# Reordering the dense work of tiles 4 to 11 and the gate in a Mamba-plus-channel-mix layer

**Trace summary.** One profiled execution on the slowest core, in us unless ns is written; L12 is line 12 of the kernel. 1 busy time (PEld: TensorE's weight loads), 2 busy tenths in 40 slices (PEclk: granted clock), 3 DMA queues, 4 the chain that ended last, 5 costly groups with the idle time before them and its releaser, 6 DMA issues.

```text
span 3999.0 us, 52652 instructions; the slowest of 8 cores (3976.9 to 3999.0 us)
## 1 busy us (share of the span) xinstructions
PE 2656.2 (66%) x11520; PEld 1363.2 (34%) x11520; DVE 3377.5 (84%) x3336; ACT 2495.8 (62%) x4020; POOL 3456.2 (86%) x1551
## 2 busy tenths in 40 slices
PE   2545655777676775867666776767757776756767
PEld 0212222333333343433433333433433333422445
DVE  0388888989998999989998999989999899999921
ACT  1477765677656765577666766567656766566613
POOL 1399999899898998999898998999998998999910
PEclk7657756788778987788878986888977887867879
DMA  8555324122241225222341324222241222311223
GB/s 115 125 91 109 92 57 112 52 70 68 89 112 47 73 63 139 52 59 69 93 106 44 86 65 113 78 57 66 76 121 54 68 71 87 97 31 34 71 95 116
DMA packets 416232, 322.39 MB, mean 81 GB/s; under 512 B 310176, under 2 KB 335140, under 8 KB 407216
## 3 DMA queue, kind: packets, MB, share of 16 engines
q1 hardware_dynamic: 401536, 293.18, 26.3%
q0 software_dynamic: 14384, 25.83, 5.3%
HBM read 318.21 MB, written 42.75 MB: 90 GB/s over the span
## 4 chain that ended last, share of the span: by engine, by line
DVE 28%; issue 23%; POOL 18%; PE 15%; DMA 7%; ACT 7%; DVEq 1%; SPq 1%; POOLq 0%; ACTq 0%
DVE s_h L899 20%; POOL s_hb L1065 14%; PE p_d L462 11%; DVE s_bd L880 5%; POOL s_bp L1056 4%; PE p_Y L462 3%; DMA s_state<-s_h 2%; ACT p_a L636 2%; DMA s_cd<-cd_bf 2%; DVE s_stat L941 1%; DVEq L88 1%; DMA s_B<-xd_row 1%; PE p_d L533 1%; ACT s_xm L702 1%; DVE s_xm L919 1%
## 5 line engine op out<-in xcount | busy, mean ns | idle before, releaser
L1065 POOL TENSOR_TENSOR s_hb<-s_h,s_B 128x1024 fp32r<-128x1024 f32 x1024 | 2395.7, 2360 | 172.7 <-PE p_Y L462 112.5
L636 ACT ACTIVATE p_a<-s_dl,s_A 128x512 f32<-128x512 f32 x2048 | 1396.2, 686 | 833.2 <-DVE s_h L899 830.9
L899 DVE TENSOR_TENSOR_SCAN s_h<-p_a,s_state,s_bd 128x512 f32<-128x512 f32 x1152 | 1396.8, 1266 | 32.0 <-DVE s_bd L880 18.0
L462 PE MATMUL p_Y<-s_hb,s_identr 128*128 128x512 f32 x2048 | 915.8, 535 | 759.4 <-POOL s_hb L1065 758.1
L1056 POOL TENSOR_TENSOR s_bp<-s_dl,s_B 128x1024 f32<-128x1024 f32 x448 | 1059.5, 2365 | 119.9 <-DMA s_B<-xd_row 113.2
L899 DVE TENSOR_TENSOR_SCAN s_h<-p_a,s_state,s_bp 128x512 f32<-128x512 f32 x896 | 1083.2, 1264 | 74.0 <-POOL s_bp L1056 43.1
L880 DVE TENSOR_TENSOR s_bd<-p_dl,s_B 128x1024 f32<-128x1024 f32 x576 | 677.2, 1213 | 155.0 <-ACT p_dl L657 144.1
L462 PEld LDWEIGHTS p_Y<-s_hb,s_identr 128*128 128x128 f32 x2048 | 400.6, 232 | 1108.8 <-issue 1076.8
L462 PE MATMUL p_d<-s_xbf,s_wz 128*128 128x512 bf16 x1024 | 360.3, 462 | 31.3 <-DVE s_xm L919 26.2
L636 ACT ACT_TABLE_LOAD x128 | 164.2, 1283 | 279.8 <-DVE s_h L899 279.8
L462 PE MATMUL p_d<-s_xbf,s_win 128*128 128x512 bf16 x1024 | 273.4, 411 | 87.4 <-DMA s_win<-win_bf 61.1
(11 more groups left out here) (63 smaller groups left out, 1966.6 us busy)
## 6 DMA issues: line engine op xcount, KB each, us to landing
s_win<-win_bf SPq DMA_DIRECT2D x128, 256.0 KB, 4.9
s_wz<-win_bf SPq DMA_DIRECT2D x128, 256.0 KB, 2.8
s_B<-xd_row SPq DMA_DIRECT2D x64, 512.0 KB, 5.6
s_wb<-wout_bf SPq DMA_DIRECT2D x32, 1024.0 KB, 5.1
s_wk<-wk_bf SPq DMA_DIRECT2D x64, 512.0 KB, 4.4
s_wb<-wr_bf SPq DMA_DIRECT2D x32, 1024.0 KB, 5.3
s_cd<-cd_bf SPq DMA_DIRECT2D x128, 128.0 KB, 2.6
s_state<-s_h SPq DMA_DIRECT2D x1024, 1.0 KB, 1.9
```

Source lines behind the costliest of these rows:

```text
L462: return pe.matmul(out, lhsT, rhs, start=first, stop=last, skip_group_check=True)
L636: act.activation(p_a[(g * N + n) % 3][:], s_dl[g % 2][:], AF.Exp, scale=s_A[:, i:i + 1]).then_inc(a_exp, 1)
L899: dve.tensor_tensor_scan(out=h_of(g, p)[:, j, :], data0=p_a[(g * N + n) % 3][:], data1=b_of(g, p)[:, j, :], initial=s_state[:, i:i + 1], o ...
L1065: pool.tensor_tensor(out=s_hb[q % 2][:], in0=h_of(g, p)[:], in1=s_B[p][:], op=OP.mult).then_inc(g_hb, 1)
```

**Old kernel.**

| | before |
|---|---|
| median of 3 runs | 4004.47 us (4002.15 to 4019.09) |
| the profiled execution's own time | 4000.52 us |
| its span on the slowest core (core 7) | 3999.0 us |
| spans of the 8 cores | 3976.9 to 3999.0 us |
| granted TensorE clock, mean of a core | 0.793 to 0.81 |
| busy: VectorE (DVE) | 3377.5 us, 84% |
| busy: GpSimd (POOL) | 3456.2 us, 86% |
| busy: TensorE (PE) | 2656.2 us, 66% |
| busy: ScalarE (ACT) | 2495.8 us, 62% |

**Reference program.**

```python
u, z = split(x @ in_proj_w.T)                 # 2048 channels each
u = silu(causal_conv4(u, conv_w))
x_dbl = u @ x_proj_w.T                        # 17 columns: dt_in and B (16 states)
delta = softplus(dt_in * dt_w + dt_b)         # (tokens, 2048)
A = -exp(A_param)                             # (2048, 16)
h[t] = exp(A * delta[t]) * h[t-1] + delta[t] * B[t]      # (2048, 16)
y[t] = sum over states of h[t] * B[t]
y = (y + u * D_param) * silu(z)
x = layernorm(x + y @ out_w.T + out_b)
xr = mu_r * x + (1 - mu_r) * shifted(x);  xk = the same with mu_k
out = sigmoid(xr @ W_r.T) * (square(relu(xk @ W_k.T)) @ W_v.T)
x = layernorm(x + out)
```

**Patch.** The dense jobs of tiles 4 to 11 are listed in another order: the transposes of the chunk before (x1t) are in tiles 6 and 7 instead of 6, its key products (k) in tiles 8 to 11 instead of 7 to 10, and the input products (u) come first in tiles 5 to 7; ScalarE's copies and activations follow, and the copies of u of tiles 5 to 7 are made in the same tile. The loads of B for pair 1 and of x move. VectorE takes 5 pairs in tiles 5 to 12 and 4 in the others, instead of 5 in every odd tile; the total is the same. In tile 0 GpSimd makes its first two products after two of its multiplications by B. On VectorE, the gate of the tile before follows the product of pair 2 instead of preceding it, and the residual of the first half precedes pair 6's scans by one pair.

```diff
--- before.py
+++ after.py
@@ -36,31 +36,36 @@
 
 def dve_pairs(g):
 
-    return 4 + g % 2
+    return 5 if 5 <= g % KE <= 12 else 4
 
 
 def dve_before(g):
 
-    return 4 * g + g // 2
+    return 4 * g + 8 * (g // KE) + min(max(g % KE - 5, 0), 8)
 
 
 def jobs_of(c, m):
 
     jobs = []
+    if live(c + 1) and 5 <= m <= 7:
+        jobs += [("u", c + 1, 2 * m - 8), ("u", c + 1, 2 * m - 7)]
     if live(c - 1):
-        if 1 <= m <= 4:
+        if 1 <= m <= 3:
             jobs += [("out", c - 1, m - 1, 0), ("out", c - 1, m - 1, 1)]
-        if m == 6:
-            jobs += [("x1t", c - 1, k) for k in range(KD)]
-        if 7 <= m <= 10:
-            jobs += [("k", c - 1, 2 * m - 14), ("k", c - 1, 2 * m - 13)]
+        if m in (6, 7):
+            jobs += [("x1t", c - 1, k) for k in range(4 * m - 24, 4 * m - 20)]
+        if 8 <= m <= 11:
+            jobs += [("k", c - 1, 2 * m - 16), ("k", c - 1, 2 * m - 15)]
     if live(c + 1) and m == 12:
         jobs += [("xp", c + 1)]
     if live(c - 1) and m >= 12:
         jobs += [("r", c - 1, m - 12, 0), ("r", c - 1, m - 12, 1),
                  ("v", c - 1, m - 12, 0), ("v", c - 1, m - 12, 1)]
-    if live(c + 1) and 4 <= m <= 11:
-        jobs += [("u", c + 1, 2 * m - 8), ("u", c + 1, 2 * m - 7)]
+    for h in range(2):
+        if live(c - 1) and m == 4:
+            jobs += [("out", c - 1, 3, h)]
+        if live(c + 1) and (m == 4 or 8 <= m <= 11):
+            jobs += [("u", c + 1, 2 * m - 8 + h)]
     if 0 <= c * KE + m + 1 < TILES:
         jobs += [("z", c * KE + m + 1)]
     if live(c + 1) and 4 <= m <= 11:
@@ -369,6 +374,8 @@
             if m == KE - 1 and live(c + 1):
                 load_B(c + 1, 0)
             save(4)
+            if m == KE - 1 and live(c + 1):
+                load_B(c + 1, 1)
             if m == 12 and live(c + 1):
                 w.wait_ge(*readout("xp", c + 1))
                 w.wait_ge(d_xd, (c + 1) * 16)
@@ -381,8 +388,6 @@
                 sync.dma_start(out=s_dtin[:], in_=xd_row[(c + 1) % 2][0:1, :].partition_broadcast(128)
                                ).then_inc(d_dtin, 16)
             save(5)
-            if m == KE - 1 and live(c + 1):
-                load_B(c + 1, 1)
             save(6)
             if m == KE - 1 and live(c + 1):
                 load_B(c + 1, 2)
@@ -399,9 +404,9 @@
                     w.wait_ge(d_cast_o, 16 * 16)
                     w.wait_ge(d_wb, wb_v(c - 1, m) - 16)
                     sync.dma_start(out=s_wb[:], in_=wout_bf[m]).then_inc(d_wb, 16)
-                if 6 <= m <= 9:
+                if 7 <= m <= 10:
                     for i in range(2):
-                        kt = 2 * m - 12 + i
+                        kt = 2 * m - 14 + i
                         if kt >= 2:
                             w.wait_ge(*full("k", c - 1, kt - 2))
                         elif c >= 2:
@@ -780,12 +785,12 @@
 
             before = (c - 1, m - 13) if m >= 13 else (c - 2, 3) if m == 0 else (-1, 0)
             exp(0)
-            if ahead and 5 <= m <= 12:
+            if ahead and (m == 5 or 9 <= m <= 12):
                 u_copy(c + 1, 2 * m - 10)
             if live(before[0]):
                 r_ln(*before, 1)
             exp(1)
-            if ahead and 5 <= m <= 12:
+            if ahead and (m == 5 or 9 <= m <= 12):
                 u_copy(c + 1, 2 * m - 9)
             if live(before[0]):
                 r_sigmoid(*before, 1)
@@ -811,6 +816,9 @@
             exp(11)
             if 0 <= g + 1 < TILES:
                 delta_psum(g + 1)
+            if ahead and 5 <= m <= 7:
+                u_copy(c + 1, 2 * m - 8)
+                u_copy(c + 1, 2 * m - 7)
             if post and m == 5:
                 rstd(0, c - 1)
             for n in range(12, 16):
@@ -818,9 +826,8 @@
                 i = n - 12
                 if post and m == 5:
                     norm1(c - 1, i)
-                if post and m == 6:
-                    x1_copy(c - 1, 2 * i)
-                    x1_copy(c - 1, 2 * i + 1)
+                if post and m in (6, 7):
+                    x1_copy(c - 1, 4 * m - 24 + i)
                 if live(c - 2) and m == 0:
                     if i == 0:
                         rstd(1, c - 2)
@@ -828,14 +835,14 @@
                         norm2(c - 2, i - 1)
                     if i == 3:
                         norm2(c - 2, 3)
-                if post and 7 <= m <= 10:
+                if post and 8 <= m <= 11:
                     if i == 1:
-                        k_relu(c - 1, 2 * m - 14)
+                        k_relu(c - 1, 2 * m - 16)
                     if i == 2:
-                        k_square(c - 1, 2 * m - 14)
+                        k_square(c - 1, 2 * m - 16)
                     if i == 3:
-                        k_relu(c - 1, 2 * m - 13)
-                        k_square(c - 1, 2 * m - 13)
+                        k_relu(c - 1, 2 * m - 15)
+                        k_square(c - 1, 2 * m - 15)
                 if post and m >= 12:
                     if i == 0:
                         r_exp(c - 1, m - 12, 0)
@@ -973,10 +980,11 @@
                 gated(rc, rq, 1)
             if on:
                 scans(g, 1)
+            if on:
+                times_b(g, 2)
             if 1 <= g <= TILES:
                 gate(g - 1)
             if on:
-                times_b(g, 2)
                 times_b(g, 3)
                 scans(g, 2)
             if live(oc):
@@ -1002,10 +1010,10 @@
                 scans(g, 5)
             if m == 0 and live(c - 2):
                 mean_scaled(1, c - 2)
+            if live(c - 1) and 1 <= m <= 4:
+                residual(c - 1, m - 1, 0)
             if on:
                 scans(g, 6)
-            if live(c - 1) and 1 <= m <= 4:
-                residual(c - 1, m - 1, 0)
             if 0 <= g + 1 < TILES:
                 times_b(g + 1, 0)
                 times_b(g + 1, 1)
@@ -1070,19 +1078,26 @@
             if 1 <= g <= TILES:
                 times_h(g - 1, 6)
                 times_h(g - 1, 7)
-            if live(c):
+            if live(c) and m == 0:
+                times_h(g, 0)
+                times_h(g, 1)
+                times_b(g, 4)
+                times_b(g, 5)
+                times_h(g, 2)
+            elif live(c):
                 if dve_pairs(g) == 4:
                     times_b(g, 4)
                 times_h(g, 0)
                 times_b(g, 5)
                 times_h(g, 1)
                 times_h(g, 2)
+            if live(c):
                 times_b(g, 6)
                 times_h(g, 3)
                 times_b(g, 7)
                 times_h(g, 4)
                 times_h(g, 5)
-            if m == 0 and live(c) and live(c + 1):
+            if m == 2 and live(c) and live(c + 1):
                 load_x(c + 1)
             if c == 0 and m < 12:
                 cast_z(m + 4)
```

**Forecast.** VectorE was taken as almost the limit, with GpSimd similarly full and the rest lost to waits; terms summed to 9 us a chunk, about 65 us over seven or eight chunks, giving 3938 us, range 3875 to 3998 us.

**Outcome.** Faster: a run takes 4.0% less time than it did.

The changed kernel takes 3843.16 us, the median of 4 runs (3841.33 to 3857.15). The kernel before took 4007.89 us, the median of 4 (4002.15 to 4019.09). The ratio is 0.9595, with a 95% interval of 0.9567 to 0.9622: 4.05% faster.

What follows compares the result with a forecast made beforehand.

Steps and rivals of the forecast that it cites:

- the job order: Tiles 4 to 6: TensorE late behind copies ScalarE makes a tile later; half of 17.4 us a chunk back, about 8 us.
- the gate: On VectorE, behind the third product: covers up to 1.2 us of each remaining wait, some 2 us a chunk.
- the pair split: Fifth pair goes where VectorE has the least other work; total of pairs unchanged, so nothing was counted.
- the start of a chunk: Tile 0: earlier B loads and the new GpSimd order give 2 us of the 4.5 beyond VectorE's work.
- tile 11: Becomes heavy with key products moved from tile 7; may take back 3 us a chunk.
- The way to the other side: Gates 1.2 us later where sums are ready, tile 11 stalls, 8 us a chunk: near 4030 us; slower by over 0.5%: 0.09.

**Why the direction was right and the size wrong.**

The forecast was 3938 us with a range of 3875 to 3998 us; measured was 3843.16 us. It was right that VectorE and GpSimd bound the tiles and that much of the loss sat in the waits around the gate, and faster was the right side. The gain was forecast at about 65 us, 9 us a chunk, and was 164.7 us, 22.6 us a chunk in chunks 1 to 6.

**Main cause, as measured.** Four edits each took away waits of VectorE or GpSimd, in tiles that these two all but fill, and their gains nearly add. With the job order alone put back the kernel is 58.8 us slower than the changed one, with the gate alone 36.4 us, with the pair split alone 29.8 us, with the start of a chunk alone (GpSimd's order in tile 0, the loads of B and x, the first half's residual) 29.4 us: 154.5 us in all, beside 164.7 us. The changed kernel did not run again beside these four; counted from the kernel before, which did (4001.33 us), the same parts are 65.4, 43.0, 36.4 and 36.0 us, 180.7 us in all. So the parts make up 94% to 110% of the gain; the job order is the largest, and no single part is the change. The waits that they took away lie in two places. VectorE's idle time at the gate fell from 182.4 to 76.8 us; it is 121.9 us with the old job order and 137.7 us with the gate in its old place, but 76.5 us with the old split and 79.6 us with the old start of a chunk. With these two it is the scans that wait longer, for GpSimd's products (31.2 and 17.6 us, 4.7 us in the changed kernel) and, with the old start, for the transfers of states (37.9 us for 22.2 us).

The forecast summed 8 us a chunk for the job order, 2 for the start, 2 for the gate and nothing for the split, less 3 for tile 11: 9 us. Measured one at a time the four are 8.3, 4.4, 4.6 and 4.0 us, and tile 11 took nothing back. The split and tile 11 are the largest misses.

**The job order: size right, reason half right.** I expected about 8 us a chunk back from tiles 4 to 6, and with the old order put back a chunk is 8.3 us longer. That the size came out is in part luck, for I put all three tiles down to convolutions that wait for copies of u made a tile later. In the kernel before this long wait (6.2 to 7.5 us in chunks 1 to 6) stood in tile 5 and neither in tile 4 nor in tile 6, and with it back tile 5 was not longer (28.8 and 28.9 us, 29.2 in the changed kernel). The waits of the other two tiles stand in the same view of tiles 4 to 7 of the kernel before:

```profile
PE p_d L533 <- ACT s_x1T L725: 6.0, 1, 6.0
...
PE p_d L462 <- DVE s_xm L919: 3.4, 1, 3.4
```

In tile 6 the transposes stood first, three filled the three banks, and the fourth waited about 6 us for a copy that ScalarE makes late in the tile, with the sums of pairs behind it. With the copies late and the input products behind the transposes the kernel took 3904.39 us, and tiles 6 and 7 31.3 us each; with all eight transposes in one tile, but the input products first, 3849.27 us, not told apart from the changed kernel. So in chunks 1 to 6 it was the order in the tile that counted, and not the number of transposes. In the last chunk, which has no input products to put first, the number shows: its tile 6 takes 29.2 us with eight transposes, where one sum had been made ahead of the wait, and 25.4 us with four, where two had. In tile 4 it was the z product, which waited 3.4 to 5.4 us for a bank that VectorE reads a tile later; this rests on the trace, as the order of tile 4 was not put back alone. What the wait of the convolution in tile 5 cost by itself is left open: with it back, GpSimd stood 3.2 us in tile 5, 1.5 us in the changed kernel.

**Tile 11: a cost that did not come.** I took off 3 us a chunk for the key products that move there. Tile 11 takes 25.7 us, 26.2 us before. TensorE was busy for 21.38 of 26.20 us in it, while VectorE was busy for 25.18 and GpSimd for 24.69 us.

**The pair split: the step that failed most clearly.** I counted nothing for it, since the total of pairs does not change. With the old split alone the kernel took 3872.99 us, 29.8 us or 4.0 us a chunk more. An equal total says little where two engines meet at every tile: by the program's buffers the scans can lead GpSimd by four pairs, half a tile, and GpSimd the sums by two. The tile then takes the longer of the two: 27.80 us of GpSimd beside 24.13 us of VectorE in tile 8, and 28.79 us of VectorE beside 24.37 us of GpSimd in tile 15, where the new split has 25.20 and 25.03 us, and 27.75 and 28.10 us. The windows I had read already showed 28.30 us of GpSimd beside 24.24 us of VectorE in tile 6.

**The gate and the start of a chunk: terms too small.** For the gate behind one product of 1.2 us I counted some 2 us a chunk, hardly two waits; with the gate put back a chunk is 4.6 us longer and 75 gates wait instead of 58. Nearly half the gates had waited: 61 of 128 in the profile before, 7 or 8 a chunk in the steady part. For the start of a chunk I counted 2 of the 4.5 us that tile 0 took beyond VectorE's work; putting the old start back costs 4.4 us a chunk, 3.7 us of it in tile 0, where GpSimd stood 4.9 us for a load of B.

**The way to the other side** that I named, gates that come 1.2 us later where the sum was ready and a tile 11 that stalls, did not happen. (At the 8 us a chunk that I named it would have ended near 4060 us, not 4030, had nothing else been gained.) Of the tiles whose gate had not waited, 13 and 15 even became shorter. Tile 2 alone grew by over 0.5 us, from 26.4 to 28.2 us. It takes 28.7 us with the gate in its old place, so the gate's place is not the reason; it takes 26.8 us with the old pair split and 26.7 us with the old start of a chunk.

A page of the Trainium skill bears on the whole chain: "PSUM — Partial Sum Buffer", section "Engine vs sequencer instructions", says that the queues of ScalarE, VectorE and GpSimd are strictly first in, first out, and that TensorE's matmuls start and complete in program order. The traces agree for TensorE: with the copies late a transpose that waited 6.99 us held back the sum behind it, and GpSimd stood 5.47 us for that sum.

**What to carry to other kernels.**

Where engines run fixed programs and meet through a few buffers, look at what stands first in a stage: a job that needs another engine's late output should come after jobs that need nothing, or everything behind it waits, and the loss shows up two engines further on. Balance two engines stage by stage rather than in total, since a few buffers carry only part of a surplus from one stage to the next. To forecast a change of several such edits, give every edit a term of its own, also one that leaves the totals as they are; here the parts measured one at a time made up 94% to 110% of the gain. The excess of a stage over its busiest engine is no bound on what it can gain: tile 0 took 31.60 us beside 30.92 us of GpSimd and gained 4.8 us, and tile 6 took 32.10 us beside 28.30 us of GpSimd and gained 6.3 us. This fits a late engine whose busy time holds operations of the stage before: GpSimd ran 14 operations in tile 0 before and 13 after, 13 and 11 in tile 6.

**What the runs showed that was not expected.**

A lower TensorE clock went with little time: in the profiled execution with the old pair split the cores of one die had a mean granted clock of 0.774 and a median span of 3866.2 us, those of the other 0.801 and 3857.5 us. That is 3.4% of the clock beside 0.2% of the time; with the copies of u late it was 2.1% (0.789 and 0.806) beside 0.5% (3900.4 and 3881.8 us). The widest gap is in an execution of the kernel with all transposes in one tile: the cores of one die had 0.718 to 0.722 and took 3852.3 to 3864.7 us, those of the other 0.803 to 0.810 and 3828.3 to 3832.4 us, about 11% of the clock beside 0.8% of the time. And four edits of a kernel in which two engines were already 84% and 86% busy gave back nearly the whole gain when undone one at a time (154.5 of 164.7 us, or 180.7 us counted from the kernel before beside them), so their waits hardly hid one another.
